# A graph network's segment maximum: offsets loaded for four groups at once, and the row comparison stored and loaded broadcast

## The edit

The comparison of each place's row number with its predecessor's is taken out of the d groups. It is done once on a [111, 2, 512] tile that is loaded from `src_row` with a shift of one place, stored to a new DRAM tensor `same_src_row`, and each d group loads its 512 values broadcast over 96 partitions. `rowt` loses its 8 leading places. The second part concerns the tables' values: `stage` on DVE and on ACT, `product` on PE and `seed` on ACT load the values of four groups together at every fourth group, ahead of their first semaphore wait (in `seed` behind the one on `x_chain`).

```diff
     s_d = nc.dram_tensor("running_max", (POS2 + P, F), F32).ap()
     a_d = nc.dram_tensor("src_table_1", (NP, D), F32).ap()
     loc_d = nc.dram_tensor("src_row", (1, LEAD + POS2), BF16).ap()
+    same_d = nc.dram_tensor("same_src_row", (1, POS2), BF16).ap()
     slots = u_d.rearrange("e f -> (e f)")
 
     whole = ExitStack()
...
                     base_c = sb(t0, "base_c", [GS, 1])
                     shift = sb(t0, "shift", [GS, 4])
                     locs = sb(t0, "locs", [GS, 2, 512], BF16)
+                    before = passed_c[:].bitcast(BF16).rearrange("p (k e) -> p k e", k=2)
                     span_i = sb(t0, "span_i", [HB, 2], I32)
                     span = sb(t0, "span", [HB, 2])
                     steps = sb(t0, "steps", [HB, 1])
...
                     upto_b = sb(t0, "upto_b", [HB, CG])
 
                 u_in_s = sb(until_d, "u_in", [P, 4, 4, F])
-                rowt = sb(until_d, "rowt", [P, 4, LEAD + 4 * P], BF16)
+                rowt = sb(until_d, "rowt", [P, 4, 4 * P], BF16)
                 same = sb(until_d, "same", [F, 4, 4 * P], BF16)
                 oh = sb(until_d, "oh_b", [P, 2, 4 * P], BF16)
                 m1_s = sb(until_d, "m1_s", [P, 2, 4, 3 * F], BF16)
...
-                same_ready = sem(t, "same_ready")
...
+                same_in = [sem(t, f"same_in{k}") for k in range(4)]
...
                     if i >= RG:
                         eng.wait_ge(sent[i % 4], 64 * ((i - RG) // 4 + 1))
 
+                def offsets_of(engine, row, i, u, kept, last, width, lo=0, count=GB):
+
+                    if u == 0:
+                        m = min(4, count - i) if isinstance(i, int) else 4
+                        rows = row[:, 4 * i:4 * i + 4 * m] if isinstance(i, int) else row[:, bass.ds(4 * i, 16)]
+                        part = rows.rearrange("p (g f) -> p g f", f=4)[:, :, lo:lo + width]
+                        kept[:] = offsets(nc, engine, part, last)
+                    return kept[width * u:width * u + width]
+
                 def alone_until(i):
 
                     return isinstance(i, int) and i <= KS
...
                         def load_u(i, u, n):
                             if isinstance(i, int) and i == 0:
                                 groups_sent(sp, CS)
-                            wait(sp, same_ready, i - 3)
-                            sp.dma_start(rowt[:, u, :], bcast(loc_d[0:1, bass.ds(4 * P * i, LEAD + 4 * P)], P, LEAD + 4 * P)).then_inc(row_in[u], 16)
+                            wait(sp, oh_ready_b, i - 3)
+                            sp.dma_start(rowt[:, u, :], bcast(loc_d[0:1, bass.ds(4 * P * i + LEAD, 4 * P)], P, 4 * P)).then_inc(row_in[u], 16)
                             wait(sp, u_turned, i - 3)
                             sp.dma_start(u_in_s[:, u], u_d[bass.ds(4 * P * i, 4 * P), :].rearrange("(j p) f -> p j f", p=P)).then_inc(u_in[u], 16)
+
+                        def load_same(i, u, n):
+                            wait(sp, top_ready, i - 3)
+                            pass_waits(sp, passed)
+                            sp.dma_start(same[:, u, :], bcast(same_d[0:1, bass.ds(4 * P * i, 4 * P)], F, 4 * P)).then_inc(same_in[u], 16)
 
                         def landed(i, u, n):
                             sp.wait_ge(row_out[u], 16 * (n + 1))
...
                                     sp.dma_start(to, of).then_inc(node_w_in, 16)
                             if now == OUT + 3:
                                 sp.wait_ge(rows_out, 32)
+                                for k in range(2):
+                                    lo = LEAD - 1 + k * POS
+                                    sp.dma_start(before[:, k, :], loc_d[:, lo:lo + POS].rearrange("a (g e) -> (a g) e", e=512)).then_inc(rows_out, 16)
+                            if now == OUT + 7:
+                                sp.wait_ge(rows_set, 10)
+                                for k in range(2):
+                                    sp.dma_start(same_d[:, k * POS:k * POS + POS].rearrange("a (g e) -> (a g) e", e=512), before[:, k, :]).then_inc(rows_out, 16)
+                            if now == OUT + 10:
+                                sp.wait_ge(rows_out, 96)
                                 sp.sem_inc(apart, 1)
                         for now in range(C_STEPS):
                             hooks(now)
-                            in_turns([("c", 0, load), ("d", 12, landed), ("d", 0, load_u)], now)
+                            in_turns([("c", 0, load), ("d", 12, landed), ("d", 0, load_u), ("d", 2, load_same)], now)
                         groups_sent(sp, CG)
-                        pipeline(sp, GB, [(12, landed), (0, load_u)], done=C_STEPS - K0, early=KS + 4)
+                        pipeline(sp, GB, [(12, landed), (0, load_u), (2, load_same)], done=C_STEPS - K0, early=KS + 4)
 
                     @block.gpsimd
                     def _(pool):
...
                             v.scalar_tensor_tensor(out=ring_p[:, at:at + 4], in0=across[:, u], scalar=float(MID), in1=spare[:, u],
                                                    op0=ALU.add, op1=ALU.min).then_inc(place_ready, 1)
 
+                        kept_m = []
+
                         def stage(i, u, n):
+                            at = offsets_of(mybir.EngineType.DVE, sf_row, i, u, kept_m, (NB - 1) * 3 * F, 2)
                             wait(dve, pre_ready, i - 1)
-                            at = offsets(nc, mybir.EngineType.DVE, sf_row[0:1, bass.ds(4 * i, 2)], (NB - 1) * 3 * F)
                             for j in range(2):
                                 last = v.tensor_copy(m1_s[:, u % 2, j, :], m1[:, bass.ds(at[j], 3 * F)])
                             last.then_inc(m1_here[0], 1)
...
                         def onehot_b(i, u, n):
                             dve.wait_ge(row_in[u], 16 * (n + 1))
                             wait(dve, pre_ready, i - 1)
-                            v.tensor_scalar(oh[:, u % 2, :], rowt[:, u, LEAD:], node_c[:], None, ALU.is_equal).then_inc(oh_ready_b, 1)
-                            wait(dve, top_ready, i - 3)
-                            v.tensor_tensor(same[:, u, :], rowt[0:F, u, LEAD:], rowt[0:F, u, LEAD - 1:LEAD - 1 + 4 * P],
-                                            ALU.is_equal).then_inc(same_ready, 1)
+                            v.tensor_scalar(oh[:, u % 2, :], rowt[:, u, :], node_c[:], None, ALU.is_equal).then_inc(oh_ready_b, 1)
 
                         def scan(i, u, n):
                             dve.wait_ge(net_ready, i + 1)
-                            dve.wait_ge(same_ready, i + 1)
+                            dve.wait_ge(same_in[u], 16 * (n + 1))
                             wait(dve, top_turned, i - 1)
                             wait(dve, top_ready, i)
                             first = isinstance(i, int) and i == 0
...
                                     marks(1, b)
                             if now == MARKS[1] + NB // 2 + 2:
                                 local_ids(1)
+                            if now == OUT + 6:
+                                dve.wait_ge(rows_out, 64)
+                                for k in range(2):
+                                    v.tensor_tensor(before[:, k, :], locs[:, k, :], before[:, k, :], ALU.is_equal).then_inc(rows_set, 1)
                             if now == K0 - 1:
                                 dve.wait_ge(m_taken, 3 * NT)
                                 dve.wait_ge(apart, 1)
...
                                 mm = m.transpose(ps_oh[0:BD, 1, P * j:P * j + P], ohd[:, i % 2, j // 2, :, j % 2], identh[:])
                             mm.then_inc(oh_turned, 1)
 
+                        kept_f = []
+
                         def product(i, u, n):
+                            at = offsets_of(mybir.EngineType.PE, pf_row, i, u, kept_f, ND * F - F, 4, count=CG)
                             pe.wait_ge(rec_in[u], 16 * (n + 1))
                             pe.wait_ge(seeded, i + 2)
-                            at = offsets(nc, mybir.EngineType.PE, pf_row[:, 4 * i:4 * i + 4], ND * F - F)
                             for j in range(4):
                                 mm = m.matmul(ps_u[:, j, :], dstT[:, u, j, :], m2[:, bass.ds(at[j], F)],
                                               start=False, stop=(j == 3), skip_group_check=True)
...
                     def _(act):
                         s = nc.scalar
 
+                        kept_x = []
+
                         def seed(i, u, n):
 
                             act.wait_ge(x_chain, ND)
+                            at = offsets_of(mybir.EngineType.Activation, xs_row, i, u, kept_x, ND * F - F, 4, count=CG)
                             act.wait_ge(seeded, i + 1)
                             wait(act, u_ready, i)
-                            at = offsets(nc, mybir.EngineType.Activation, xs_row[:, 4 * i:4 * i + 4], ND * F - F)
                             for j in range(4):
                                 last = s.copy(ps_u[:, j, :], more[:, bass.ds(at[j], F)])
```

(8 more changed lines are left out.)

## What the kernel has to compute

```python
msg_1 = x @ W_m1.T + b_m1
msg_2 = x @ W_m2.T + b_m2
msg_e = edge_attr @ W_me.T + b_me
msg = relu(msg_1[row] + msg_2[col] + msg_e)          # row = src, col = dst, 96 channels
msg = relu(msg @ W_net.T + b_net)
agg = segment_max(msg, row, num_segments=6250)
agg = where(isfinite(agg), agg, 0.0)
out = x @ W_o1.T + b_o1 + (agg @ W_o2.T + b_o2)
...
x = layernorm(x + out)                               # then the second layer, not touched
```

## The kernel as it stood

| what | value |
|---|---|
| median of three (lowest to highest) | 2663.01 us (2660.39 to 2665.74) |
| profiled execution, its own time | 2658.01 us |
| its span in the trace | 2656.4 us |
| mean granted TensorE clock | 0.948 |
| busy: PE / DVE / ACT / POOL | 80% / 71% / 52% / 65% |
| DMA | 272.67 MB, mean 103 GB/s |

### Its profile

The page is one execution under the profiler, slowest core; times in us unless marked ns, Lnnn a source line. Parts: engine busy times, 40 slices in busy tenths (PEclk is TensorE's granted clock), DMA queues, the critical chain, the costliest instruction groups (busy, mean ns, idle before and its releaser), DMA issues. The chain is left out here.

```text
span 2656.4 us, 78792 instructions
## 1 busy us (share of the span) xinstructions
PE 2112.2 (80%) x20612; PEld 1817.1 (68%) x20613; DVE 1889.9 (71%) x8077; ACT 1390.7 (52%) x4080; POOL 1714.7 (65%) x1841
## 2 busy tenths in 40 slices
PE   7699867664988888788888787777777777778777
PEld 6688766664777777656666567666767767767777
DVE  8799868553888888677778865655656666666666
ACT  1377556543777777656666574333433333344335
POOL 7377777777777777705411116777777777777765
PEclk8799989776999999989999899999999999999998
DMA  9355453113555555478878612222222222222211
GB/s 255 83 122 125 119 122 89 55 47 79 147 142 140 140 143 142 132 185 211 211 193 197 148 43 61 53 52 52 53 53 52 52 52 52 53 53 53 52 43 49
DMA packets 428329, 272.67 MB, mean 103 GB/s; under 512 B 351840, under 2 KB 395946, under 8 KB 427962
## 3 DMA queue, kind: packets, MB, share of 16 engines
q1 hardware_dynamic: 198904, 108.04, 16.5%
q0 software_dynamic: 54176, 96.13, 13.7%
q10 hardware_dynamic: 175010, 65.62, 9.9%
HBM read 148.45 MB, written 127.59 MB: 104 GB/s over the span
## 5 line engine op out<-in xcount | busy, mean ns | idle before, releaser
L1359 POOL DMA_INDIRECT edge_in_src_order<-ring_u,ring_p x784 | 771.6, 984 | 251.7 <-issue 209.5
L2027 POOL DMA_INDIRECT a_rows<-src_table,src_c x782 | 738.7, 945 | 257.8 <-issue 238.0
L2150 ACT ACTIVATE h<-ps_h 128x512 f32<-128x512 f32 x208 | 124.2, 597 | 581.1 <-PE ps_h L2109 541.7
L2104 PE MATMUL ps_h<-a_rows,ident 128*128 x1664 | 236.2, 285 | 209.3 <-SPq L2038 208.4
L2104 PEld LDWEIGHTS ps_h<-a_rows,ident 128*128 128x128 f32 x1664 | 201.6, 191 | 240.7 <-issue 240.6
L1604 PEld LDWEIGHTS bank<-m,dstT 128*128 128x128 f32 x1568 | 204.5, 203 | 216.8 <-issue 215.6
L2062 DVE TENSOR_TENSOR hsumT<-hsumT,ps_s 128x128 f32 x832 | 239.2, 288 | 158.7 <-issue 69.4
L1604 PE MATMUL bank<-m,dstT 128*128 x1568 | 235.3, 296 | 132.3 <-ACT bank L1735 117.8
L2071 DVE TENSOR_SCALAR ohd_f<-niota,dloc_c 128x128 f32<-128x128 bf16 x832 | 186.4, 313 | 200.1 <-PE ps_s L2118 171.4
L1452 DVE TENSOR_TENSOR_SCAN top<-same,top,bank 96x512 f32<-96x512 bf16 x221 | 280.7, 1270 | 67.5 <-PE bank L1640 63.0
L1632 PE MATMUL bank<-msg,wnet_s 97*96 97x512 f32 x444 | 240.0, 622 | 54.8 <-DVE top L1452 53.5
(11 more groups left out here) (352 smaller groups left out, 4784.1 us busy)
## 6 DMA issues: line engine op xcount, KB each, us to landing
u_in<-edge_in_src_order SPq DMA_DIRECT2D x222, 192.0 KB
running_max<-row ACTq DMA_DIRECT2D x222, 192.0 KB
rowt<-src_row SPq DMA_DIRECT2D x222, 130.0 KB
running_max<-zero_rows ACTq DMA_DIRECT2D x37, 576.0 KB
edge_in_src_order<-ring_u,ring_p POOLq DMA_INDIRECT x784
a_rows<-src_table,src_c POOLq DMA_INDIRECT x782
dge_attributes_by_column<-in_edge_attrT SPq DMA_DIRECT2D x8, 784.0 KB, 11.1
dstT<-dge_attributes_by_column SPq DMA_DIRECT2D x196, 32.0 KB
```

Of the source, the lines that this page charges most:

```text
L1359: pool.indirect_dma_start(u_d, bass.IndirectOffsetOnAxis(ring_p[:, j:j + 1], 0), ring_u[:, j, :], None).then_inc(sent[i % 4], 16)
L2027: pool.indirect_dma_start(a_rows[:, c % (4 * RING), :], None, a_d, bass.IndirectOffsetOnAxis(src_c[:, c:c + 1], 0)).then_inc(got[g % RING] ...
L2104: m.matmul(ps_h[k][:, j, :], ident[:], a_rows[:].rearrange("p c d -> p (c d)")[:, bass.ds(slot[j], D)], start=(j == 0), stop=False, skip_g ...
```

## On the chip

Run time stayed within half a per cent, down by 0.41%.

| | median, us | lowest to highest |
|---|---|---|
| before (6 runs) | 2664.49 | 2660.39 to 2665.74 |
| after (6 runs) | 2653.98 | 2649.68 to 2654.78 |
| ratio | 0.9959 | 95% interval 0.9949 to 0.9968 |
| profiled execution after, its own time / its span | 2653.82 / 2652.1 | granted clock 0.938 |

A forecast was written before the change was run, and what follows sets the result against it. GpSimd was taken to bound the scattering stretch, where nothing is gained, and the DMA engines the 132 groups running alone, at about 2.68 us each: 132 x 0.12 = 16 us saved, giving 2647 us, range 2630 to 2670.

The forecast's parts named there:

- What DVE, PE and ACT save beside GpSimd moves nothing.: Scattering groups, up to about 1107 us: GpSimd's indirect DMAs set the pace, 1.25 us each, so other engines' savings gain nothing.
- DVE is full at 2.8 us a group; without the comparison PE is next.: 132 groups running alone: DVE idles only 10.5 us in all; relieved to 2.1 to 2.2 us, it leaves PE limiting.
- PE's floor: Groups running alone: PE's least time, about 2.53 us a group; by PE alone the gain would be 34 us.
- Loading four groups at once cuts half to three quarters of the loading.: DVE in groups running alone: a guess that this share of 0.46 us of offset loading a group goes.
- The DMA engines become the limit at about 2.68 us.: Groups running alone: the added broadcast load makes DMA the limit, saving 132 x 0.12 = 16 us.
- The forecast sum of 43 us: Groups running alone: DMA packet time a group, 37.6 plus 5 to 7 us for the new load, over 16 engines.
- The engines cannot be kept over 92% busy, 2676 us.: Groups running alone, strongest opposing case: DMA needs 2.9 us a group, adding 13 us; slower was given 0.15.

## Afterwards

### Why the prediction came true in its time and not in its reasons

The time, 2653.98 us, lies in the forecast range of 2630 to 2670 and the gain, 10.5 us, beside the 16 us forecast. The main cause of the outcome is one that the prediction did not have. The change consists of a part that saves 57 us and a part that takes 50 of them back: with the stored comparison alone the kernel took 2602.8 us (ratio to the kernel before 0.9781, interval 0.9761 to 0.9800), and with the offsets loaded for four groups added to it 2652.7 us (0.9963). What takes them back is ACT's load of eight block offsets for `stage`: it lasts 2.35 us in one piece, and PE waits about 1.5 us at every fourth group for the copies behind it, so that a group of 512 places takes 2.73 us and not 2.33. These times of a group, and the medians of loads unless said otherwise, are from 1180 to 1420 us, where these groups run alone.

**"What DVE, PE and ACT save beside GpSimd moves nothing."** Right, though the stretch runs to 1132 us and not to 1107 as was read from the strip. DVE came 35.8 us earlier to the point where the last scatters must have landed (1081.7 us instead of 1117.5), and the wait there grew from 20.1 to 57.7 us. GpSimd issued its last scatter at 1134.0 us, against 1132.1 before. The preparation of the new row lies in this stretch as well. It is the loading for four groups that brought the engines forward here: the same wait was 22.3 us with the stored comparison alone (first line) and 56.2 us with the loading for four groups alone (second line).

```profile
DVE oh_b L1474 <- DMA rowt<-src_row: 22.3, 1, 22.3
...
DVE oh_b L1458 <- DMA rowt<-src_row: 56.2, 1, 56.2
```

So the part that costs 50 us further on does help in this stretch, where GpSimd hides what it gains. Whether that comes from the rarer loads or from their place ahead of the waits is open.

**"DVE is full at 2.8 us a group; without the comparison PE is next."** Right, and more so than forecast. (Half to three quarters of 0.46 us of loading off 2.80 - 0.42 us are 2.04 to 2.15 us for DVE, not 2.1 to 2.2; that changes nothing, as PE's floor stands above it.) DVE's 0.42 us was on the path: with the comparison taken out alone, 240 us held 103 groups instead of 85, and PE was busy for 239.7 of them. The size of PE's floor, the time of a group below which PE cannot go, was off: 2.33 us, not 2.53. It had been taken as the cycle less the idle time that the trace puts down before the network product (0.26 us). But a matmul's end is modelled in the profile, and part of the wait for the scan seems to lie under such ends. In one group of the timeline before, the network product starts 0.86 us behind the start of the one-hot product (1302.21 to 1303.07), just after a scan that ends at 1303.01; with the comparison taken out it is 0.67 us (1301.46 to 1302.13). The pace that PE can keep is seen only where it never waits.

**"Loading four groups at once cuts half to three quarters of the loading."** This is the step that failed and that cost most. The register loads from the offset tables, 1180 to 1420 us, before the change (count: shortest/median/longest ns; two values each):

```profile
L79 ACTq TENSOR_LOAD <-rows_b x85: 498/697/967, 1180.6 to 1417.9; - x85
L79 DVEq TENSOR_LOAD <-rows_b x85: 523/723/1107, 1181.1 to 1418.8; - x85
```

and after (eight values each):

```profile
L79 DVEq TENSOR_LOAD <-rows_b x22: 2232/2310/3147, 1178.7 to 1410.0; - x22
L79 ACTq TENSOR_LOAD <-rows_b x22: 2062/2346/2530, 1180.7 to 1411.9; - x22
```

On ACT four groups take 2.35 us in one piece, against four times 0.70. So a sixth is saved there (0.59 us a group instead of 0.70) and a fifth on DVE, not half or more, and that is not even the point. PE's loads for its own products in the scattering stretch save hardly anything. The median between 660 and 1050 us was before, for four values,

```profile
L79 PEldq TENSOR_LOAD <-rows_b x70: 328/332/455, 664.3 to 1046.0; - x70
```

and after, for sixteen,

```profile
L79 PEldq TENSOR_LOAD <-rows_b x19: 1108/1297/1719, 677.8 to 1038.5; - x19
```

The number of values alone does not set the length of a load. Between 200 and 600 us ACT loads only for `seed`, before the change four adjacent values in every group and after it sixteen adjacent ones at every fourth:

```profile
L79 ACTq TENSOR_LOAD <-rows_b x87: 305/310/967, 200.5 to 596.0; - x87
L79 ACTq TENSOR_LOAD <-rows_b x21: 1007/1022/1297, 208.1 to 583.1; - x21
```

Sixteen adjacent values took 1.02 us, less than half of the 2.35 us of the eight for `stage`, which lie in four pairs with gaps between them. They differ in place and in stretch too, so that the gaps are the reason is likely and not shown. A load of eight adjacent values was not run; it may be much shorter than 2.35 us.

What matters here is that a long load stands in one piece. ACT's part of a turn in the timeline after (start, duration in us; idle time before and its releaser in brackets; lines left out in between):

```profile
1301.20 0.48 ACT L1810 COPY row<-bank 128x384 f32<-128x384 f32 x1 [0.40 <-PE bank L1670]
...
1301.36 0.83 PE L1653 MATMUL bank<-oh_b,m_s 128*96 128x128 bf16 x12
1301.45 0.38 ACTq L1814 DMA_DIRECT2D running_max<-row  x1
...
1302.03 1.05 PE L1662 MATMUL bank<-msg,wnet_s 97*96 97x512 f32 x2
...
1302.92 0.49 PE L1670 MATMUL bank<-ident,top 96*128 96x96 f32 x4
...
1303.25 0.60 PE L1645 MATMUL bank<-ident,u_in 128*96 128x128 f32 x4
...
1304.47 0.77 ACT L1798 COPY m_s<-m 128x288 bf16 x2 [2.79 <-issue]
...
1305.38 0.84 PE L1653 MATMUL bank<-oh_b,m_s 128*96 128x128 bf16 x12 [1.53 <-ACT m_s L1798]
```

ACT's turned rows are copied from 1301.20, the store goes out, and the list of register loads has one on ACT that starts at 1302.0 and takes 2.33 us. Nothing else of ACT starts until its copies of the table at 1304.47. PE runs through its product of the one-hot at 1301.36, the network product, the turn of the maxima and the turn of `u_in`, and then waits 1.53 us, because the next product needs the staged blocks. It happened 22 times in 240 us, 20 times for ACT's copies and twice for DVE's. On the average of four turns ACT would just have kept up: 1.71 us of work in a turn (174.6 us for 102 groups, with the comparison alone) and 0.59 of loading are 2.30 us, and PE's turn is 2.33. The sum fits; the piece does not, with staging buffers for two groups only.

A load of one group's two values does fit. On ACT, 1.71 + 0.62 us just fill PE's turn of 2.33. On DVE it runs beside work; the timeline with the comparison alone:

```profile
1299.27 1.27 DVE L1482 TENSOR_TENSOR_SCAN top<-same,top,bank 96x512 f32<-96x512 bf16 x1
...
1300.47 0.32 DVE L1474 TENSOR_SCALAR oh_b<-rowt,node_c 128x512 bf16<-128x512 bf16 x1
...
1301.21 0.38 DVE L1468 COPY m_s<-m 128x288 bf16 x2 [0.41 <-issue]
```

and the one load of DVE that starts between 1300 and 1302 us:

```profile
L79 DVEq TENSOR_LOAD <-rows_b x1: 852/852/852, 1300.2 to 1300.2; - x1
```

It starts at 1300.2, while the scan that began at 1299.27 is still running and the one-hot is yet to come, and so most of its 0.85 us passes beside work. That fits what the Trainium skill says in "Perfetto Trace Analysis", section "DVE / Act Engine Instruction (TENSOR_ADD, Activation, etc)": the sequencer pushes an instruction into a wait queue and is then ready to fetch the next while the engine works. With the stage offsets loaded only once and never again, and those of `product` and `seed` still for four groups, the kernel took 2599.6 us, 3.2 us less than with a load of two values in every group: the small loads had been nearly free, and the loads of `product` and `seed` do no harm. Loading the stage offsets by two groups gave 2644.5 us (ratio to the kernel before 0.9922), and loading them by four on ACT with DVE at one 2654.3 us (0.9964), no better than with both at four (0.9963). So ACT's long load suffices for the whole loss. Against 2.33 us a group it is 0.31 us where both engines load by two groups (1.32 us a load on ACT), and 0.40 us by four (2.3 us), while the loading per group stays about the same, 0.6 to 0.7 us. Loading by two groups costs three quarters of what loading by four does, although the piece is little more than half as long. Whether the place of the load, ahead of the wait instead of behind it, has a share in this was not tried and is open.

**"The DMA engines become the limit at about 2.68 us."** Wrong, although 2.73 us was measured. With the same transfers in every group, but offsets loaded by single groups, a group took 2.33 us; the packets' shares then added up to 104% of 16 engines' time and the core moved 283 GB/s. The forecast sum of 43 us of packet time a group over 16 engines was too large and no floor: 1.044 x 240 x 16 / 103 = 39 us a group were found, and they fitted into 2.33 us. The new load adds about 4 us to the load queue's 21.1 us a group (58.4% of 260 x 16 us over 96 groups are 25.3), where 5 to 7 had been put. A limit that was not there stood in for a cost that was not seen, and gave nearly the right time; that is luck. By the Trainium skill, "Perfetto Trace Analysis", section "Identifying the Most-Contended Engine", DMA is to be judged by the bytes moved against what the memory can give and not by occupancy, as 16 engines make occupancy misleading. The trace agrees: occupancy of 91% and of 104%, and none of PE, DVE and ACT waiting for a load at either.

**"The engines cannot be kept over 92% busy, 2676 us."** This way to a longer time, DMA engines that cannot be filled, did not happen, for the same reason: with the stored comparison alone the share was 104%.

### What to carry to other kernels

Batching a small cost makes it rarer and longer. If the cost was hidden beside work that the engine already had in hand, batching may expose it on the engine that feeds the limit, so look at how long the longest piece becomes and how many turns the buffers behind it bridge, and not at the sum alone. The same batching can help in one stretch and hurt in the next, as it did here. And time the parts of a change apart: here one part was worth 57 us alone, and its companion took 50 of them back.

### What the runs showed that was not expected

- A register load gets longer with the number of values, but the number alone does not set it: for `stage` it took 0.70, 1.32 and 2.35 us on ACT and 0.72, 1.09 and 2.31 us on DVE for two, four and eight values (one, two and four separate pairs), and for adjacent values 0.31 us for four and 1.02 for sixteen on ACT, 0.33 and 1.30 on PE (medians).
- The packet time of the DMA queues can add up to more than 16 engines' time (104%, and 105% with the stage offsets loaded once, at 286 GB/s), without PE, DVE or ACT waiting for a load. A share near 90% was therefore no sign in this kernel that the DMA engines are at their end.
